# Gated cross-attention and quantised feed-forward: order of loads, gate weights, stores and casts in the attention stage

### What is the reference?

```python
def reference(x, ctx, mask, g_xattn, g_ffn, rms_scale, q_w, kv_w, out_w, w_gate, w_up, w_down):
    # x (2, 2048, 512), ctx (2, 128, 512), 4 heads of 128, one key/value head
    def xattn(x):                       # on layernorm(x)
        xn, mn = rmsnorm(x, rms_scale), rmsnorm(ctx, rms_scale)
        q = rope(einsum('BTD,NDH->BTNH', xn, q_w)) * 128 ** -0.5
        k, v = einsum('BSD,cKDH->cBSKH', mn, kv_w)
        probs = softmax(where(mask, q @ rope(k).T, -2.38e38))
        return einsum('BTNH,NHD->BTD', probs @ v, out_w)
    def ffn(x):                         # on layernorm(x)
        # act_qdq: one scale for the whole tensor, max|x| / 32767; lpbq: 4 bits, blocks of 32
        x = act_qdq(x)
        up = act_qdq(x @ lpbq(w_up).T)                       # 512 -> 1536
        gate = act_qdq(x @ lpbq(w_gate).T)
        gate = act_qdq(gate * fixed_qdq_u16(sigmoid(gate)))
        return act_qdq(gate * up) @ lpbq(w_down).T
    x = x + tanh(g_xattn) * xattn(layernorm(x))
    return x + tanh(g_ffn) * ffn(layernorm(x))
```

### What was edited?

Six things move. The Tanh of the two gates goes from the start of ScalarE's list to behind the key transposes, with its loads now on SyncE's queue; two of the four query-weight loads go to ScalarE's queue, ahead of the others. The statistics, normalising and transposing of the third chunk's rows go ahead of the first value parts and probabilities. Gate-weight groups come every 6 slots instead of 7, and their transposed parts are loaded at other slots and places. The stores of the last two hidden-state chunks go behind the first chunk's quantised rows. ScalarE casts those first four rows. The last tile's variance is taken ahead of its peaks. The diff, cut to its core:

```diff
@@ -582,19 +583,21 @@
             rope(1)
             rope_keys()
             rope(2)
+            x_stats(2 * TPC)
+            x_stats(2 * TPC + 1)
             rope(3)
             values_edge()
             row_max(0)
             values_scale()
+            x_stats(2 * TPC + 2)
+            x_stats(2 * TPC + 3)
+            x_rows(2 * TPC, 3 * TPC)
             values_low(0, 0)
             values_low(0, 1)
             row_inverse(0)
             row_max(1)
-            for n in range(2 * TPC, 3 * TPC):
-                x_stats(n)
-            x_rows(2 * TPC, 3 * TPC)
+            rope(4)
             row_inverse(1)
-            rope(4)
             values_low(0, 2)
             rope(5)
             values_low(0, 3)
@@ -625,12 +628,15 @@
                     dve.wait_ge(w_summed, at(M_PIECES - 1))
                     step(nc.vector.tensor_reduce(w_row, M_SUM, axis=AX.X, op=ALU.max), "w_row")
                 residual(m)
-            statistics(TILES - 1)
-
-
-            dve.wait_ge(h_stats, at(TILES - 1))
-            dve.wait_ge(steps, n_steps[0])
-            step(nc.vector.tensor_scalar(ra, var_h, 1e-5, None, ALU.add), "var_h")
+            last = TILES - 1
+            dve.wait_ge(h_ready, at(last))
+            step(nc.vector.bn_stats(BN_H[:, last, :], H[:, last, :]))
+            step(nc.vector.bn_aggr(MV_H[:, last, :], BN_H[:, last, :]))
+            posted(nc.vector.tensor_scalar(ra, var_h, 1e-5, None, ALU.add))
+            marks["var_h"] = n_steps[0]
+            nc.vector.tensor_reduce(hmax[:, last:], H[:, last, :], axis=AX.X, op=ALU.max)
+            nc.vector.tensor_reduce(hmin[:, last:], H[:, last, :], axis=AX.X, op=ALU.min).then_inc(h_stats, 1)
+            dve.wait_ge(h_stats, at(last))
             posted(nc.vector.tensor_tensor(hmax, hmax, mean_h, ALU.subtract))
             posted(nc.vector.tensor_tensor(hmin, mean_h, hmin, ALU.subtract))
             dve.wait_ge(steps, n_steps[0])
@@ -649,15 +655,20 @@
             dve.wait_ge(st_gl, 4 * 16)
 
 
-            def quantise_row(n, s, turn):
-                if not isinstance(turn, int) or turn > 0:
-                    dve.wait_ge(ld_xt[s], turn * 16)
+            def scaled_row(n, s):
                 nc.vector.tensor_scalar(XI[:, s, :], H[:, n, :], col(mean_h, n), col(c_h, n),
                                         ALU.subtract, ALU.mult).then_inc(xi_ready, 1)
+
+            def row_rest(n, s):
+                nc.vector.tensor_tensor(XHL[:, s, 1, :], XI[:, s, :], XHL[:, s, 0, :], ALU.subtract).then_inc(xl_ready, 1)
+
+            def quantise_row(n, s, turn):
+                dve.wait_ge(ld_xt[s], turn * 16)
+                scaled_row(n, s)
                 dve.wait_ge(xi_ready, at(n))
                 nc.vector.tensor_copy(XHL[:, s, 0, :], XI[:, s, :]).then_inc(xh_ready, 1)
-                dve.wait_ge(xh_ready, at(n))
-                nc.vector.tensor_tensor(XHL[:, s, 1, :], XI[:, s, :], XHL[:, s, 0, :], ALU.subtract).then_inc(xl_ready, 1)
+                dve.wait_ge(xh_ready, at(n - TPC))
+                row_rest(n, s)
 
             def peak_of_gate(r, k):
@@ -674,10 +685,14 @@
                 nc.vector.tensor_reduce(col(u_peak, c * UPC + k), unit, axis=AX.X, op=ALU.max,
                                         apply_absolute_value=True).then_inc(up_peaked, 1)
 
-            for tt in range(TPC):
-                quantise_row(tt, tt, 0)
-            for tt in range(TPC):
-                quantise_row(TPC + tt, tt, 1)
+            for n in range(TPC + 1):
+                if n < TPC:
+                    scaled_row(n, n)
+                if n > 0:
+                    dve.wait_ge(xh_first, n)
+                    row_rest(n - 1, n - 1)
+            for n in range(TPC, 2 * TPC):
+                quantise_row(n, n - TPC, 1)
             dve.wait_ge(peaks, PK["w_down"])
             power_scale(w_all, w_pow, w_scale, w_undo)
@@ -911,16 +926,14 @@
                 nc.scalar.activation(high, raw, ACT.Copy).then_inc(whi_ready, 1)
 
 
+            for n in (2, 3):
+                act.dma_start(QW[:, :, n, :], q_w[n].rearrange("(k p) h -> p k h", p=P)).then_inc(ld_qw, 16)
             act.dma_start(RMS, rms_scale.rearrange("(k p) -> p k", p=P),
                           allow_slow_non_contiguous=True).then_inc(ld_rms, 16)
-            act.dma_start(gates[:, 0:1], g_xattn.partition_broadcast(P)).then_inc(ld_gates, 16)
-            act.dma_start(gates[:, 1:2], g_ffn.partition_broadcast(P)).then_inc(ld_gates, 16)
             for i in range(2):
                 act.dma_start(KVW[:, i], kv_w[i, 0].rearrange("(k p) h -> p k h", p=P)).then_inc(ld_kv, 16)
             act.dma_start(MU8[0:1], mask.unsqueeze(0)).then_inc(ld_small, 16)
             act.dma_start(RK, rope_k).then_inc(ld_small, 16)
-            act.wait_ge(ld_gates, 32)
-            step(nc.scalar.activation(gates, gates, ACT.Tanh), "tanh")
             act.wait_ge(ld_ctx, 16)
             for b in range(BATCH):
                 last = nc.scalar.activation(CSQ[:, b], CX[:, b], ACT.Square, accum_out=c_sum[:, b:b + 1])
@@ -993,20 +1006,22 @@
                 nc.scalar.activation(KT1[:, b], bank4[KT_B[b]][:, 0, :], ACT.Copy)
                 step(nc.scalar.activation(KT2[:, b], bank4[KT_B[b]][:, 1, :], ACT.Copy), f"kt{b}")
 
+            act.wait_ge(ld_gates, 32)
+            step(nc.scalar.activation(gates, gates, ACT.Tanh), "tanh")
             nc.scalar.activation(ca, ident[:, 0:BATCH], ACT.Exp)
             exps(0)
             values_high(0, 0)
             values_high(0, 1)
-            probs_high(0)
-            exps(1)
             act.wait_ge(steps, marks[f"row{2 * TPC}"])
             norm_row(2 * TPC)
             norm_row(2 * TPC + 1)
+            probs_high(0)
+            exps(1)
+            norm_row(2 * TPC + 2)
+            values_high(0, 2)
+            norm_row(2 * TPC + 3)
             probs_high(1)
-            values_high(0, 2)
-            norm_row(2 * TPC + 2)
             values_high(0, 3)
-            norm_row(2 * TPC + 3)
 
             for m in range(TILES):
                 if m + ROW_AHEAD < TILES:
@@ -1017,8 +1032,6 @@
                     exps(t)
                 if m < NH:
                     values_high(1, m)
-                if gate_turn(m, 3):
-                    gate_high(*gate_turn(m, 3))
                 j, e = divmod(m - M_FIRST, 3)
                 if 0 <= j < M_PIECES // 2 and e < 2:
                     i = 2 * j + e
@@ -1027,8 +1040,13 @@
                                          accum_out=M_SUM[:, i:i + 1]).then_inc(w_summed, 1)
                 for t in softmax_at(m):
                     probs_high(t)
+                if gate_turn(m, 3):
+                    gate_high(*gate_turn(m, 3))
             nc.scalar.activation(ca, ident[:, 0:BATCH], ACT.Sqrt)
             root_of("var_h", "root_var_h", rb, ra)
+            for n in range(TPC):
+                act.wait_ge(xi_ready, at(n))
+                nc.scalar.activation(XHL[:, n, 0, :], XI[:, n, :], ACT.Copy).then_inc(xh_first, 1)
 
 
             def take_mm(c, o, up=False, late=False):
@@ -1204,12 +1222,12 @@
             query(0)
             query(1)
             query(2)
+            query(3)
             pe.wait_ge(asteps, AS["knvt1"])
             pe.wait_ge(steps, marks["kr"])
             for b in range(BATCH):
                 nc.tensor.transpose(bank4[KT_B[b]][:, 0, :], KR[:, b], ident)
                 step(nc.tensor.transpose(bank4[KT_B[b]][:, 1, :], KR2[:, b], ident), f"kt{b}")
-            query(3)
             pe.wait_ge(ld_ow, 16)
             values(0, 0)
             values(0, 1)
@@ -1244,7 +1262,7 @@
                 i = 0
                 for a, x_part in ((0, 0), (0, 1), (1, 0)):
                     for k in range(KD):
-                        last = nc.tensor.matmul(banks[o % MM][:, :], W[:, o, a, k, :], XT[:, cx, x_part, k, :],
+                        last = nc.tensor.matmul(banks[o % MM][:, :], W[:, W_AT[o], a, k, :], XT[:, cx, x_part, k, :],
                                                 start=i == 0, stop=i == 3 * KD - 1)
                         i += 1
                 last.then_inc(mm_ready, 1)
@@ -1353,25 +1371,25 @@
 
             for n in range(2 * TPC):
                 row_low(n)
+            row_low(2 * TPC)
+            row_low(2 * TPC + 1)
             normalise(0)
             probs_low(0)
-            row_low(2 * TPC)
+            row_low(2 * TPC + 2)
             normalise(1)
-            row_low(2 * TPC + 1)
+            row_low(2 * TPC + 3)
             probs_low(1)
-            row_low(2 * TPC + 2)
-            row_low(2 * TPC + 3)
             for m in range(TILES):
                 if m + ROW_AHEAD < TILES:
                     row_low(m + ROW_AHEAD)
                 for t in softmax_at(m):
                     normalise(t)
-                if gate_turn(m, 5):
-                    gate_low(*gate_turn(m, 5))
+                if gate_turn(m, 4):
+                    gate_low(*gate_turn(m, 4))
+                for t in softmax_at(m):
```

(50 more changed lines are left out.)

### What did one profiled run look like?

One profiled execution on the slowest core, in us unless ns is written; L12 is line 12 of the kernel. 1 busy time (PEld: TensorE's weight loads), 2 busy tenths in 40 slices (PEclk: granted clock), 3 DMA queues, 4 the chain that ended last, 5 costly groups with the idle time before them and its releaser, 6 DMA issues.

```text
span 1165.8 us, 15400 instructions
## 1 busy us (share of the span) xinstructions
PE 1017.6 (87%) x4830; PEld 488.0 (42%) x4830; DVE 909.8 (78%) x1512; ACT 554.8 (48%) x889; POOL 142.0 (12%) x134
## 2 busy tenths in 40 slices
PE   2989998999399999999999999999100799999998
PEld 2535555555144444444444444444000344444443
DVE  6789898896778888886588889999999934555551
ACT  4354545534023333223499998766799411212220
POOL 2244556555100000000000000000000000000000
PEclk9999999999699999999999999999655799999999
DMA  9865848575846566665989983224897534444440
GB/s 257 259 136 109 226 94 216 119 161 110 204 139 182 187 198 198 180 198 204 237 285 289 303 288 149 108 100 152 202 374 271 181 147 161 174 150 155 157 174 36
DMA packets 203407, 217.68 MB, mean 187 GB/s; under 512 B 145378, under 2 KB 157794, under 8 KB 201314
## 3 DMA queue, kind: packets, MB, share of 16 engines
q1 hardware_dynamic: 201344, 216.57, 61.3%
q10 hardware_dynamic: 2018, 0.59, 0.2%
HBM read 105.98 MB, written 76.55 MB: 157 GB/s over the span
## 4 chain that ended last, share of the span: by engine, by line
PE 69%; DVE 13%; issue 9%; POOL 3%; ACT 3%; DMA 2%; ACTq 0%; SPq 0%; POOLq 0%; DVEq 0%
PE bank L1247 43%; PE bank L1275 19%; PE bank L1289 3%; DVE arena L527 2%; PE bank L1198 2%; PE bank L1169 2%; DMA arena<-arena 2%; DVE arena L383 1%; ACT arena L962 1%; DMA arena<-in_L_xattn_kv_w 1%; DVE arena L507 1%; POOL arena L1327 1%; DVE arena L542 1%; DVE arena L540 1%; POOL arena L1334 1%
## 5 line engine op out<-in xcount | busy, mean ns | idle before, releaser
L1247 PE MATMUL bank<-arena 128*128 x2304 | 500.2, 380 | 15.1 <-DMA arena<-arena 15.1
L1247 PEld LDWEIGHTS bank<-arena 128*128 128x128 f16 x2304 | 226.1, 98 | 289.2 <-issue 19.1
L1048 ACT ACTIVATE arena<-bank,arena 128x512 f32<-128x512 f32 x180 | 126.4, 702 | 196.6 <-PE bank L1247 194.6
L1275 PE MATMUL bank<-arena 128*128 128x512 f16 x1008 | 217.7, 379 | 0.0
L1275 PEld LDWEIGHTS bank<-arena 128*128 128x128 f16 x1008 | 98.6, 98 | 118.9
L1110 ACT ACTIVATE arena<-arena 128x1024 int16<-128x1024 f32 x42 | 48.2, 1149 | 163.7 <-DMA arena<-up_scratch 135.2
L857 DVE SCALAR_TENSOR_TENSOR arena<-arena 128x1024 int16<-128x1024 int16 x48 | 61.4, 1280 | 75.5 <-ACT arena L1110 75.5
L1289 PE MATMUL bank<-arena 128*128 128x512 f16 x144 | 34.1, 402 | 90.1 <-DVE arena L866 90.1
L1198 PE MATMUL bank<-arena 128*128 128x512 f16 x384 | 91.4, 390 | 6.4 <-DMA arena<-arena 6.3
L1169 PE MATMUL bank<-arena 128*128 128x512 f16 x384 | 90.7, 388 | 6.3 <-DVE arena L527 3.3
L666 DVE TENSOR_REDUCE arena<-arena 128x1024 f32 (+1 forms) x48 | 58.4, 1216 | 42.6 <-ACT arena L1048 42.6
(11 more groups left out here) (194 smaller groups left out, 1267.1 us busy)
## 6 DMA issues: line engine op xcount, KB each, us to landing
arena<-up_scratch SPq DMA_DIRECT2D x84, 512.0 KB, 5.0
gate_scratch<-arena SPq DMA_DIRECT2D x48, 512.0 KB, 2.7
arena<-gate_scratch SPq DMA_DIRECT2D x48, 512.0 KB, 5.0
up_scratch<-arena SPq DMA_DIRECT2D x48, 512.0 KB, 3.2
h_scratch<-arena SPq DMA_DIRECT2D x8, 1024.0 KB, 4.5
arena<-h_scratch SPq DMA_DIRECT2D x8, 1024.0 KB, 4.9
arena<-in_x SPq DMA_DIRECT2D x7, 1024.0 KB, 8.7
out<-arena SPq DMA_DIRECT2D x7, 1024.0 KB, 4.4
```

The source lines that it names most:

```text
L1048: nc.scalar.activation(STG[:, k % 3, o % 2, :], banks[o % MM][:, :], ACT.Copy, scale=(u_undo if up else g_undo)[:, o:o + 1]).then_inc(stg_ ...
L1247: last = nc.tensor.matmul(banks[o % MM][:, :], W[:, o, a, k, :], XT[:, cx, x_part, k, :], start=i == 0, stop=i == 3 * KD - 1)
L1275: last = nc.tensor.matmul(banks[par * TPC + tt][:, :], part[:, par, o, tt * P:(tt + 1) * P], WD[:, o // KD, :, a, o % KD, :], start=i == 0 ...
```

### How long did it take before?

| what | value |
|---|---|
| median of 3 runs | 1167.11 us |
| the profiled execution | 1167.93 us, span 1165.8 us |
| PE busy | 1017.6 us (87%) |
| DVE / ACT / POOL busy | 909.8 / 554.8 / 142.0 us |
| mean granted TensorE clock | 0.946 |
| longest single PE waits | 16.3 us at the start, 15.1 us ahead of the gate stage (L1247) |

### What did the forecast say?

TensorE was taken to bound attention up to 288 us, chains outside TensorE from there to 335. The terms 7 + 0.2 - 0.3 + 1.5 gave 8.4 us, to 1158.7 us, 80% between 1154.5 and 1164.5.

### What happened to the run time?

New time over old: 1.0052, so slower.

The kernel became slower: 1175.07 us (median of 5 runs, 1173.97 to 1175.59) against 1168.71 us of the kernel before beside it, ratio 1.0052 (0.5% slower), 95% interval 1.0039 to 1.0065. The profiled span is 1173.0 us against 1165.8.

A forecast was written before the change was run, and what follows sets the result against it.

The forecast's parts named there:

- the start, which the prediction put at zero: Kernel start: path held by key/value weights, landed at 14.7 us; their issue moves little, so zero gain.
- The third chunk's rows ahead: TensorE's waits in 50 to 100 us (6.4 us not busy) may lose 1.5 us by the earlier third chunk.
- The end of the stage: Attention stage's end: gate groups every six slots finish by slot 24; last output ends near 298, not 305.4; gain 7 us.
- the prediction's strongest way to the other side: Slots 3 to 23: crowded gate work delays softmax, key/value weights land later; 1170 us; slower given 0.06.
- ScalarE's casts: First four rows, gate stage: casts give almost nothing; two scalings now precede the first transpose, so 0.3 us loss charged.
- The last variance ahead of its peaks: Last tile, end of the attention stage: taking its variance before its peaks gives about 0.2 us.
- the late Tanh: Kernel start: Tanh waits until 11.15 us, but the key/value weights hold the path, so zero gain.

### Why was the prediction wrong?

Forecast were 1158.7 us and a gain of 8.4 us; measured were 1175.07 us and a loss of 6.4 us. The slots below are the steps of the attention stage, one for each tile of 128 rows, marked by the tile's residual addition. In the profiled executions the changed kernel is 7.2 us longer than the one before, 15.6 us from the forecast. Up to slot 4 it loses 6.0 us where 1.5 were to be gained; from slot 4 to 24 it loses 8.6 us where nothing was put down; from slot 24 to 31 it gains 7.5 us where 7 were to be gained.

**The main cause of the loss is the start, which the prediction put at zero.** It said that the path is held by the key/value weights and that moving their issue does little. In the changed kernel they do hold the path; the size was wrong: ScalarE took those weights at 19.53 us instead of 14.76, and everything behind moved along. With the loads of query heads 2 and 3 put back on SyncE's queue alone, the kernel took 1169.34 us instead of 1175.07, 5.7 us of the 6.4 by the medians (by the ratios 0.35 of 0.52%, or 4.1 us), and every slot from 5 to 24 came 6.6 us earlier. I had looked at which issue stands ahead of which on ScalarE's queue. That order alone does not decide: with the key/value weights issued ahead of the two query loads there, they came at 12.56 us and the kernel stayed at 1175.11 us. The query weights then arrived late (VectorE took them at 21.13 us; at 14.89 with the loads on SyncE), and so did the mask and the key table, last on that queue. GpSimd got these at 22.09 us instead of 15.30 and made the first rows' low halves only after them; the chain that ended last runs through this wait. Two loads fewer on SyncE's list also let the second chunk of x go out at 3.87 us instead of 5.82 and run beside loads that the first query needs. By the Trainium skill, page "DMA: Bandwidth & Descriptors", section "Queues, rings and completion order", each DMA engine takes turns between the queues it has work for, packet by packet. The trace is in line with that and does not prove it: loads of 256 KB took 9.3 us to land on one queue and 15.0 us on the other in the same run, but at different places of the queues. That the two query loads on ScalarE's queue are the cause is what the run shows; whether by the bytes of x that now compete or by their own 512 KB ahead of the rest of that queue is open.

**The third chunk's rows ahead were forecast to gain 1.5 us and cost about 2.** TensorE waited 4.96 us, until 83.78 us, for the value parts (the low halves of the value products) that now come later on VectorE and ScalarE, and then worked at the lower clock level. The stretches around that wait and around a later one, with the granted clock third from the end of each line:

```profile
80.00:85.00 5.00, 1.22 (x2) 0.50 (x2) 4.96 (x8) 3.47 (x11) 2.88 (x3) 0.84 0.57 106
85.00:90.00 5.00, 5.00 (x20) 3.72 (x19) 4.72 (x15) 2.33 (x4) 2.01 (x2) 0.50 0.69 156
185.00:190.00 5.00, 0.92 (x5) 0.20 (x2) 4.84 (x12) 3.46 (x12) 1.15 (x1) 0.92 0.97 315
190.00:195.00 5.00, 4.62 (x19) 3.85 (x20) 4.93 (x9) 2.70 (x8) 4.31 (x4) 0.50 1.05 194
```

With the old order put back alone the kernel took 1172.47 us, 2.6 us less by the medians and 2.0 by the means, from runs that scatter over 5.3 us. With the query loads also on SyncE's queue it is worth 1.5 us by the medians and nothing by the profiled spans (1166.6 and 1166.5), so its size depends on what stands around it.

**The end of the stage came as forecast; the middle paid for it.** Forecast were 7 us off the end. From slot 24 to slot 31 the changed kernel takes 29.17 us instead of 36.66, 7.5 us less. Slots 4 to 24 take 164.08 us instead of 155.45, 8.6 us more. This had been the prediction's strongest way to the other side, softmax delayed where VectorE is busy 116 of 130 us, at 1170 us. It was real, and leaving it out of the sum is the largest miss. VectorE's waits for ScalarE's exponentials between slots 4 and 24 grow from 14.0 to 23.6 us. The first line is the kernel before (113.3 to 268.8 us), the second the changed one (119.3 to 283.4 us), each with total, times and longest:

```profile
DVE arena L514 <- ACT arena L962: 14.0, 7, 2.8
...
DVE arena L515 <- ACT arena L975: 23.6, 9, 3.4
```

With the whole gate schedule put back (and both early parts undone) slots 4 to 24 took 155.33 us again instead of 164.31, the same waits of VectorE 14.0 us instead of 23.6, and the kernel 1165.19 us instead of 1167.83: the new schedule takes 9.0 us in the middle, returns 5.0 at the end there, and costs 2.6 us in all by the medians. Forecast for it was a gain of 7. The end returns 5.0 us there and 7.5 in the changed kernel, so that the forecast of 7 came this close is in part luck. Spacing and order both have a part: with seven slots and the new order the middle is 5.4 us shorter than with six, and still 3.2 us longer than before (the end then loses 8.6 us, and that kernel took 1179.38 us). Which step of the new order takes those 3.2 us was not tried. Most of the growth in that kernel falls in slots in which GpSimd makes a low half and a value part of gate weights (slot 5 takes 8.2 us from the slot before it, 6.5 before the change; slots 11, 18 and 19 grow too), but slots 4 and 12 have both and do not grow, so this is not shown.

**The small terms.** ScalarE's casts were charged 0.3 us: the first transpose is issued 1.69 us after the first scaling instead of 1.36, the four issues still take 5.4 us, and the wait ahead of the gate stage is 15.6 us instead of 15.1. The last variance ahead of its peaks was forecast at 0.2 us and gives nothing: from the last residual addition to the first scaling it is 6.26 us, against 6.19. The two gate loads off ScalarE's queue, put at zero with the late Tanh, seem to be a gain: in the kernel with query loads, third chunk and gate schedule as before, ScalarE takes the key/value weights at 12.41 us instead of 14.76, slot 4 comes 2.5 us earlier, and the kernel is 2.8 us faster than before, ratio 0.9975. These loads were not tried alone: that kernel also keeps the late Tanh, the later stores, ScalarE's casts and the early variance.

### What carries over to other kernels?

Before a load moves to another queue, list what stands behind it there, down to the smallest load, and what its old queue will then issue earlier: bytes that nobody waits for yet may compete with those that the first product needs. Here a late start was carried through to the end, although the stage behind it waits on several engines. When background work is packed closer to free the end of a stage, price the stretch that receives it as well as the one that loses it, marking both with one instruction that comes once a step. A wait of TensorE can also cost time behind it: after the waits of 4.96 and 4.46 us here the granted clock was 0.50 over the next whole stretch of 5 us.

### What was not expected of the hardware?

Loads of the same 256 KB landed after 9.3 us or 15.0 us in one run, by the queue and place they were issued on; the DMA engines' mean busy share was 0.85 from 4 to 8 us of that run and above 1.0 from 8 to 20 us. Issues themselves slow down: two of these loads took ScalarE's sequencer 1.21 us before the change and 3.48 us behind the query loads. After TensorE's wait of 4.96 us, which ended at 83.78 us, the granted clock was 0.50 in 85 to 90 us, the 1.2 GHz level, and again 0.50 in 190 to 195 us, after a wait of 4.46 us and a stretch with 0.92 of 5 us busy. After a wait of 1.46 us, which ended at 224.50 us, it was 1.00 in 225 to 230 us.
